# Self-attention scores as three half-precision products of 32 rows for two heads, two fills at a time on neighbouring row groups

## What was changed

- The queries (float32 before) and the keys are each split into a float16 value and a float16 remainder: ScalarE makes the queries' first part, VectorE the rest.
- The keys are no longer spread into eight blocks of one head each: a product covers the 32 rows of a couple of heads, with two key blocks in which the other head's 16 rows are zero.
- A fill's scores are three float16 products (first x first, remainder x first, first x remainder) for each couple of heads. Two fills that follow each other use neighbouring groups of 32 rows and are issued alternately, in two of four banks.
- Fills 0 to 3 now take two heads of each block of eight, so both query blocks are made before the first fill.
- The loops go by two fills: VectorE takes the maxima of both, then the transposed blocks of the two before; ScalarE does a fill's exponentials ahead of the copy of two fills earlier; TensorE issues scores, then weighing, then transposes.
- The side work (projection, normalisation, router of the first 128 tokens, first experts) is placed anew and uses bank 6 instead of 5.

The diff (the declaration of one more semaphore is left out):

```diff
         w_proj_sb = sb("w_proj_sb", [P, DC, D], F32)
         head_rows = sb("head_rows", [P, SH8], F32)
         diag4 = sb("diag4", [P, 4, P], BF16)
-        sq = sb("sq", [P, DC, N], F32)
+        sq_hi = sb("sq_hi", [P, DC, N], F16)
+        sq_lo = sb("sq_lo", [P, DC, N], F16)
+        sk_hi = sb("sk_hi", [P, 2, N], F16)
+        sk_lo = sb("sk_lo", [P, 2, N], F16)
+        pair_rows = sb("pair_rows", [P, 2], F32)
         sv_hi = sb("sv_hi", [P, NQ, SHD + 1], F16)
         sv_lo = sb("sv_lo", [P, NQ, SHD + 1], F16)
         smax = sb("smax", [P, FILLS, 4], F32)
...
 
         k_st_f32 = k_st[:, :, :].rearrange("p a m -> p (a m)").bitcast(F32)
         sp = k_st_f32[:, 0:FILLS * 512].rearrange("p (f n) -> p f n", n=512)
-        sk_blocks = k_st_f32[:, FILLS * 512:16 * 512].rearrange("p (h n) -> p h n", h=SH8)
         v_flat = v[:, :, :, :].rearrange("p t a n -> p (t a n)")
         yt = sb("yt", [P, DC, N], F32)
 
...
 
 
             if f < FILLS_0:
-                return f // 2, 0, 4 * (f % 2), 4, P
+                return 0, (2 * f, 2 * f + 1, SH8 + 2 * f, SH8 + 2 * f + 1), P
             f -= FILLS_0
-            return f // 4, 1, 2 * (f % 4), 2, 2 * P
+            return 1, (2 * f, 2 * f + 1), 2 * P
+
+        def fill_bank(f):
+
+            return (bank[0], bank[1], bank[2], bank[5])[f % 4]
 
         def gated(e):
 
...
 
             def take_queries(c, psum, made):
                 act.wait_ge(sproj_ready, made)
-                act.activation(sq[:, c, :], psum[:, 0:N], ACT.Copy, scale=S_SCALE).then_inc(sq_taken, 1)
+                act.activation(sq_hi[:, c, :], psum[:, 0:N], ACT.Copy, scale=S_SCALE).then_inc(sq_taken, 1)
 
             take_queries(0, kv_b[1], 2)
+            take_queries(1, kv_b[0], 3)
             for f in range(FILLS + 2):
+                if f < FILLS:
+                    _, heads, keys = fill(f)
+                    act.wait_ge(s_neg, f + 1)
+                    for h in range(len(heads)):
+                        last = act.activation(sp[:, f, h * keys:(h + 1) * keys],
+                                              fill_bank(f)[:, h * keys:(h + 1) * keys], ACT.Exp,
+                                              bias=sneg[:, f, h:h + 1])
+                    last.then_inc(s_exp, 1)
                 if f >= 2:
                     act.wait_ge(s_pt, f - 1)
                     act.copy(spt_of(f - 2)[0], bank[3 + f % 2][:, :]).then_inc(s_pt_hi, 1)
-                if f < FILLS:
-                    _, _, _, heads, keys = fill(f)
-                    act.wait_ge(s_neg, f + 1)
-                    for h in range(heads):
-                        last = act.activation(sp[:, f, h * keys:(h + 1) * keys],
-                                              bank[f % 3][:, h * keys:(h + 1) * keys], ACT.Exp,
-                                              bias=sneg[:, f, h:h + 1])
-                    last.then_inc(s_exp, 1)
-                if f == 1:
-                    take_queries(1, bank[2], 3)
             for s in range(TE):
                 act.wait_ge(h_ready, s + 1)
                 if s >= 2:
...
 
             dve.wait_ge(sproj_ready, 1)
             dve.wait_ge(consts, ALL_CONSTS)
-            for h0, h1, k0, k1 in ((0, SH8 // 2, 0, P), (SH8 // 2, SH8, 0, P), (0, SH8, P, N)):
-                dve.tensor_tensor(sk_blocks[:, h0:h1, k0:k1], repeated(max_b[0][:, k0:k1], h1 - h0),
-                                  head_rows[:, h0:h1].rearrange("p (h a) -> p h a", a=1).broadcast_to([P, h1 - h0, k1 - k0]),
+            link(dve.tensor_reduce(pair_rows[:, :], head_rows[:, :].rearrange("p (b a) -> p a b", a=2), AX_X, ALU.max))
+
+            def take_keys(k0, k1, made):
+                keys_psum = max_b[0][:, k0:k1]
+                dve.tensor_tensor(sk_hi[:, :, k0:k1], repeated(keys_psum, 2),
+                                  pair_rows[:, :].rearrange("p (h a) -> p h a", a=1).broadcast_to([P, 2, k1 - k0]),
                                   ALU.mult).then_inc(sk_ready, 1)
+                dve.wait_ge(sk_ready, made + 1)
+                for a in range(2):
+                    dve.scalar_tensor_tensor(sk_lo[:, a, k0:k1], keys_psum, pair_rows[:, a:a + 1], sk_hi[:, a, k0:k1],
+                                             ALU.mult, ALU.subtract).then_inc(sk_ready, 1)
+
+            def take_queries_lo(c, psum, made):
+                dve.wait_ge(sproj_ready, made)
+                dve.wait_ge(sq_taken, c + 1)
+                dve.scalar_tensor_tensor(sq_lo[:, c, :], psum[:, 0:N], S_SCALE, sq_hi[:, c, :],
+                                         ALU.mult, ALU.subtract).then_inc(sq_lo_ready, 1)
+
+            take_keys(0, P, 0)
+            take_queries_lo(0, kv_b[1], 2)
+            take_queries_lo(1, kv_b[0], 3)
+            take_keys(P, N, 3)
             dve.memset(sv_hi[:, :, SHD:SHD + 1], 1.0)
             dve.memset(sv_lo[:, :, SHD:SHD + 1], 0.0).then_inc(sproj_taken, 1)
             def take_values():
...
                 dve.tensor_tensor(sv_lo[:, :, 0:SHD], sv_psum, sv_hi[:, :, 0:SHD], ALU.subtract).then_inc(sproj_taken, 1)
 
             def negative_maxima(f):
-                heads = fill(f)[3]
+                heads = len(fill(f)[1])
                 dve.wait_ge(s_scores, f + 1)
-                link(dve.tensor_reduce(smax[:, f, 0:heads], bank[f % 3][:, :].rearrange("p (h k) -> p h k", h=heads),
+                link(dve.tensor_reduce(smax[:, f, 0:heads], fill_bank(f)[:, :].rearrange("p (h k) -> p h k", h=heads),
                                        AX_X, ALU.max))
                 dve.tensor_scalar(sneg[:, f, 0:heads], smax[:, f, 0:heads], -1.0, float(np.log(P_SCALE)),
                                   ALU.mult, ALU.add).then_inc(s_neg, 1)
...
                 link(ins)
                 link(dve.tensor_tensor(gates[:, h, :], first_gate[:, h, :], second_gate[:, h, :], ALU.add))
 
-            for f in range(FILLS + 2):
-                if f < FILLS:
-                    negative_maxima(f)
-                if f == 1:
+            for g in range(FILLS // 2 + 1):
+                if g < FILLS // 2:
+                    negative_maxima(2 * g)
+                    negative_maxima(2 * g + 1)
+                if g == 0:
                     take_values()
-                if f >= 2:
-                    take_transposes(f - 2)
-                if f == FILLS_0 + 3:
+                if g == 4:
+                    take_tile(yt, 0, bank[6], yt_psum, 1, yt_ready)
+                if g == 5:
+                    normalise_tile(0, NQ + 1)
+                if g >= 1:
+                    take_transposes(2 * g - 2)
+                    take_transposes(2 * g - 1)
+                if g == 3:
                     head_outputs(0)
-                if f == FILLS_0 + 4:
-                    take_tile(yt, 0, bank[5], yt_psum, 1, yt_ready)
-                if f == FILLS_0 + 5:
+                if g == 4:
                     dve.wait_ge(sproj_out, 1)
-                    add_and_measure(0, bank[5])
-                if f == FILLS_0 + 6:
-                    normalise_tile(0, NQ + 1)
-                if f == FILLS_0 + 7:
-                    take_tile(xt, 0, bank[5], xt3_psum, 1, xt3_ready)
+                    add_and_measure(0, bank[6])
+                if g == 5:
+                    take_tile(xt, 0, bank[6], xt3_psum, 1, xt3_ready)
             def gate_up(s):
                 dve.wait_ge(silu_ready, s + 1)
                 dve.tensor_tensor(gated(s), bank[s % 3][:, P:2 * P], act_h[:, s % 2, :], ALU.mult).then_inc(gated_ready, 1)
...
                 ins.then_inc(sproj_ready, 1)
 
             self_queries(0, kv_b[1])
-
-            def self_scores(f):
-                c, tile, h0, heads, nk = fill(f)
-                pe.wait_ge(sk_ready, min(f + 1, 2) if tile == 0 else 3)
-                pe.wait_ge(sq_taken, c + 1)
-                if f >= 3:
-                    pe.wait_ge(s_exp, f - 2)
-                pe.matmul(bank[f % 3][:, :], sq[:, c, tile * P:(tile + 1) * P], sk_blocks[:, h0:h0 + heads, 0:nk],
-                          start=True, stop=False)
-                diagonal = bank[f % 3][:, :].rearrange("p (h k) -> p h k", h=heads)[:, :, nk - P:nk]
-                pe.matmul(diagonal, ident_b[:, :], diag4[:, 0:heads, :], start=False, stop=True).then_inc(s_scores, 1)
+            self_queries(1, kv_b[0])
+
+            def self_scores(g):
+                tile, heads, nk = fill(2 * g)
+                pe.wait_ge(sk_ready, 3 if g == 0 else 6)
+                pe.wait_ge(sq_taken, DC)
+                pe.wait_ge(sq_lo_ready, DC)
+                if g >= 2:
+                    pe.wait_ge(s_exp, 2 * g - 2)
+                for half in range(len(heads) // 2):
+                    for m, (queries_part, keys_part) in enumerate(((sq_hi, sk_hi), (sq_lo, sk_hi), (sq_hi, sk_lo))):
+                        for f in (2 * g, 2 * g + 1):
+                            c, first = divmod(fill(f)[1][2 * half], SH8)
+                            r = slice(SHD * first, SHD * first + 2 * SHD)
```

(62 more changed lines are left out.)

## The computation

```python
qkv = layernorm(x) @ w_attn                      # 256 tokens, D = 256, HEAD_D = 16
q = qkv[..., :D].reshape(B, T, 16, 16).transpose(0, 2, 1, 3)
k = qkv[..., D:D + 16]                           # one head of keys for all
v = qkv[..., D + 16:]
att = einsum('bhqd,bkd->bhqk', q, k) / sqrt(16)
att = softmax(where(causal, att, -inf))
y = einsum('bhqk,bkd->bhqd', att, v)
x = x + y.reshape(B, T, D) @ w_proj
```

## Baseline

| | |
|---|---|
| time, median of 3 (lowest to highest) | 550.81 us (547.9 to 552.45) |
| the profiled execution's own time | 553.05 us |
| span of the profiled execution | 551.3 us |
| mean granted clock of TensorE | 0.981 |
| TensorE busy | 502.3 us (91%) |
| VectorE busy | 428.4 us (78%) |
| ScalarE busy | 376.1 us (68%) |
| GpSimd busy | 322.3 us (58%) |
| score products of self-attention (L1259), 24 instructions | 12.4 us busy |

### Profiler output for the unedited kernel

One profiled execution on the slowest core, in us unless ns is written; L12 is line 12 of the kernel. 1 busy time (PEld: TensorE's weight loads), 2 busy tenths in 40 slices (PEclk: granted clock), 3 DMA queues, 4 the chain that ended last, 5 costly groups with the idle time before them and its releaser, 6 DMA issues.

```text
span 551.3 us, 15883 instructions
## 1 busy us (share of the span) xinstructions
PE 502.3 (91%) x5678; PEld 391.6 (71%) x5678; DVE 428.4 (78%) x752; ACT 376.1 (68%) x707; POOL 322.3 (58%) x289
## 2 busy tenths in 40 slices
PE   3887999899987998999889999998999897789997
PEld 3455768776885687868766778677867786665796
DVE  6798388788874887888756896989678869968774
ACT  3564877887785777877767788778877785326511
POOL 7484856785676566855775578557855775400000
PEclk8998999999998999999989999999999999999999
DMA  8948842214220514051303222323231310000000
GB/s 206 237 109 209 239 113 58 61 31 124 59 59 12 127 34 93 20 136 37 87 14 87 58 64 65 90 55 72 55 102 43 82 46 1 2 1 2 1 1 20
DMA packets 25197, 40.14 MB, mean 73 GB/s; under 512 B 4528, under 2 KB 9392, under 8 KB 25136
## 3 DMA queue, kind: packets, MB, share of 16 engines
q1 hardware_dynamic: 25136, 39.23, 28.9%
HBM read 13.79 MB, written 0.26 MB: 25 GB/s over the span
## 4 chain that ended last, share of the span: by engine, by line
PE 72%; DVE 16%; issue 6%; DMA 2%; ACT 2%; SPq 1%; DVEq 0%; POOL 0%; ACTq 0%
PE bank L1028 12%; PE bank L1043 11%; PE bank L1057 9%; PE bank L1119 9%; PE bank L1103 9%; PE bank L1104 8%; PE bank L1129 4%; DVE max_part L684 3%; PE bank L1314 3%; DMA v<-in_ctx_tail 2%; DVE v L722 2%; DVE q_both L731 2%; DVE q_both L728 1%; PE bank L1322 1%; PE bank L1259 1%
## 5 line engine op out<-in xcount | busy, mean ns | idle before, releaser
L477 POOL TENSOR_TENSOR probs_lo<-probs,probs_hi 128x512 f16<-128x512 f32 x244 | 285.2, 1180 | 144.0 <-ACT probs_hi L530 130.0
L525 ACT ACTIVATE probs<-bank 128x512 f32<-128x512 f32 x256 | 153.4, 599 | 82.6 <-PE bank L1104 61.9
L684 DVE TENSOR_REDUCE max_part<-bank 128x1 f32<-128x512 f32 x256 | 165.5, 683 | 14.9 <-PE bank L1057 14.9
L1103 PE MATMUL bank<-q_both,k_st 128*128 128x256 f16 x512 | 128.2, 277 | 21.4 <-DVE q_both L738 15.5
L530 ACT ACTIVATE probs_hi<-bank 128x512 f16<-128x512 f32 x232 | 138.5, 597 | 0.0
L1104 PE MATMUL bank<-q_both,k_st 128*128 128x256 f16 x512 | 128.1, 276 | 0.0
L1119 PE MATMUL bank<-v,probs_hi 128*128 128x129 f16 x1024 | 100.5, 222 | 6.1 <-DVE probs_hi L818 6.1
L1119 PEld LDWEIGHTS bank<-v,probs_hi 128*128 128x128 f16 x1024 | 77.1, 99 | 31.8 <-DVE probs_hi L818 9.3
L1057 PE MATMUL bank<-k_hi,q_pad 128*128 128x512 f16 x256 | 94.6, 379 | 1.7 <-DVE max_part L684 1.3
L1129 PE MATMUL bank<-v,probs_lo 128*128 128x65 f16 x1024 | 71.6, 193 | 0.6 <-POOL probs_lo L477 0.4
L1103 PEld LDWEIGHTS bank<-q_both,k_st 128*128 128x128 f16 x512 | 50.3, 98 | 28.5 <-DVE q_both L738 12.0
(11 more groups left out here) (177 smaller groups left out, 781.2 us busy)
## 6 DMA issues: line engine op xcount, KB each, us to landing
k_st<-k_hi SPq DMA_DIRECT2D x128, 128.0 KB, 2.4
k_st<-k_lo SPq DMA_DIRECT2D x64, 128.0 KB, 2.4
kv_raw<-in_w_kv SPq DMA_DIRECT2D x9, 256.0 KB, 2.7
w_sb<-in_w SPq DMA_DIRECT2D x1, 1280.0 KB, 12.7
q_raw<-in_w_q SPq DMA_DIRECT2D x9, 128.0 KB, 2.5
probs<-in_ctx_main SPq DMA_DIRECT2D x2, 512.0 KB, 7.2
probs<-in_ctx_tail SPq DMA_DIRECT2D x4, 256.0 KB, 9.0
v<-in_ctx_main SPq DMA_DIRECT2D x2, 512.0 KB, 11.9
```

The costliest lines, as they stand in the source:

```text
L477: pool.tensor_tensor(probs_lo[:, t % PROBS, :], probs[:, t % PROBS, :], probs_hi[:, t % PROBS, :], ALU.subtract).then_inc(lo_ready, 1)
L525: act.activation(probs[:, t % PROBS, :], score_b[t % 2][:, :], ACT.Exp).then_inc(probs_ready, 1)
L684: dve.tensor_reduce(max_part[:, j % 4, j // 4:j // 4 + 1], banks[j % len(banks)][:, :], AX_X, ALU.max).then_inc(max_taken, 1)
L1103: pe.matmul(o, k_st[:, one, sl], q_stack(odd)[:, one, :], start=True, stop=False)
```

## A guess before measuring

The prediction took a ScalarE-VectorE loop of about 4.1 us for two fills as the bound, not TensorE. +2.4 us (loop), +0.8 us (emptying) and some 1.5 us sooner at the start were summed to +1.7 us: 552.2 us, between 548.5 and 556.

## On the chip

The edit cost 1.5% of the run time.

The changed kernel took 560.48 us (median of 4 runs, 558.36 to 564.04), the kernel before 549.65 us beside it. The two medians are 10.8 us apart. The ratio is 1.015, with a 95% interval of 1.0098 to 1.0203, which is about 8 us. (Every ratio with an interval in this document was computed over fast executions alone, and differs somewhat from the quotient of the medians beside it.) 552.2 us was predicted, with 548.5 to 556 as the range.

The account below looks back on a forecast made before the run.

Parts of the forecast that it names:

- slower loop over four couples: Self-attention, ScalarE and VectorE waiting on each other: about 4.1 us for two fills against 3.5, +2.4 us over four couples.
- emptying the pipeline: End of the self-attention loop, now drained by couples of fills: adds about 0.8 us.
- -1.5 us at the start: Start of the fills: exponentials of fill 2, late before because of the second query block, come some 1.5 us sooner.
- the products become cheap and the gain can't be had: TensorE's scores: at most 0.64 us a fill against 0.86, TensorE needing 1.2 to 1.5 us; the stage doesn't get that.
- splitting keys and queries: VectorE before the fills: this work about replaces that of the wide masked key blocks.
- the expert stage moves along unchanged: Expert stage behind self-attention: shifts with it, its own length the same.
- the clock as a rival of small chance: Idle TensorE gets a lower clock, expert products at half speed for 5 us or more: about 557 us; over 1% slower: 0.13.

## Afterwards

### Why the prediction was wrong

The kernel became slower by 1.5% (ratio 1.015; medians 549.65 and 560.48 us), where 552.2 us and a change within 1% were forecast. It works in "fills" of 512 columns of scores, taken two at a time; the forecast added up +2.4 us for a slower loop over four couples, +0.8 us for emptying the pipeline, -1.5 us at the start and nothing for TensorE's clock, 1.7 us in all. The main cause is the new order of the queues: with the old float32 products and the new order the self-attention stage (from VectorE's first operation on the keys to the last reciprocals of row sums) took 37.9 us, against 30.5 before and 38.5 changed, so that the new products add 0.6 us on top. With the new products and three moves in the queues (ScalarE's copy ahead of the exponentials, TensorE's transposes ahead of the weighing, those of the normalised tokens behind those of the fills) it took 32.9 us, and the whole kernel 553.75 us against 554.6 (ratio 1.002). Of the 8.0 us, about 4.8 are waits of the order at whole clock and 3.2 are TensorE's halved clock: those 3.2 are read from the run with idle time filled by unused products, in which the stage from the maximum of fill 4 on ran at whole clock. The costs of the order and of the products don't add up: with the new products in the old order the stage took 44.5 us, 14 more than before.

At whole clock the terms of the sum measured: -0.13 us up to the maximum of fill 4 instead of -1.5; +2.27 us from there to that of fill 10, where 0.6 a couple makes 1.8; +2.90 us on to the last remainder (VectorE's last subtraction) instead of 1.4, which is 0.6 for the last couple and 0.8; and -0.25 us behind it. That is 4.8 us, and the clock adds 3.2 where the sum had nothing. (Added to the 550.8 us before, the forecast's own 1.7 us also gives 552.5 and not 552.2.)

**Right: the products become cheap and the gain can't be had.** The forecast put a fill's three products at 0.64 us at most, and half of that if two row groups (neighbouring groups of 32 rows) overlap; at whole clock a fill's took 0.38 us. At half clock two products of 512 columns on neighbouring row groups took 0.40 to 0.43 us, as one alone did when the new products ran in the old order. That is full overlap.

The Trainium skill says of this, in "TensorEngine Tiling (Array Packing)", Key Properties, that different tiles can load weights and multiply in parallel, and that changing the tiling mode drains TensorE. The trace agrees with the first; for the second, the chain of waits of the changed kernel has two masks behind 32-row products at 0.32 us, at whole clock, where one mask took 0.11 us before. With the new products in the old order, at whole clock, a step from a 32-row product to a mask or back took 0.20 and 0.22 us, and one from product to product 0.11 us, all of 256 columns. That the extra 0.1 us is the drain is not shown by a run.

**Right: the loop.** The forecast closed a loop of 4.1 us for two fills between ScalarE and VectorE, since exponentials stand ahead of copies (of the transposed blocks) and two maxima ahead of two remainders (the subtractions behind the copies). Measured: 4.09 us, and about 4.1 with the old products. Its terms held too: 0.92 us from maximum to exponentials (0.93 forecast), 2.54 for two turns of exponentials and copy (2 x 1.27), 0.6 for the last subtraction. It costs 1.54 us from fill 4 to fill 8 and 0.7 us on to fill 10. Putting the copy first took 3.2 us off the stage (part of it clock), but the loop only fell to 3.57 us, because the copy then waited for TensorE's transposes, queued behind its weighing of the values.

**Wrong: "emptying the pipeline by couples adds about 0.8 us".** From the maximum of fill 10 to the last remainder the stage lost 3.6 us (5.54 to 9.18), 2.9 of them at whole clock. The forecast had no term for the side work in TensorE's queue. But its transposes of the normalised tokens (for the experts) stand ahead of those of fills 8 and 9, so TensorE idled 2.23 us for VectorE's normalisation, and ScalarE's copy of fill 8 waited 1.21 us. The copy of fill 10 then waited 2.25 us for transposes behind the weighing, at half clock. Moving the tokens' transposes behind took 2.1 us off that stretch.

**Wrong: "some 1.5 us sooner" at the start.** Counted from the keys, fill 2's exponentials did come 1.05 us sooner (7.54 us against 8.59). Part of the rest went to splitting keys and queries, which the forecast set equal to the work that it replaces: the first maximum started 4.29 us behind the first operation on the keys, 2.74 before. And by the maximum of fill 4 only 0.13 us was left (11.32 against 11.45), because that maximum stands in VectorE's queue behind two remainders, which waited for copies behind exponentials. With the copy first it was 10.04 us.

**Wrong: "the expert stage moves along unchanged", with the clock as a rival of small chance.** The forecast saw that an idle TensorE might lose its clock, priced that at 557 us, and gave a clearly slower time 0.13. TensorE ran 17 us at half clock, with the first experts' products in it. It cost 3.2 us: 0.75 us between the maxima of fills 8 and 10, 0.74 us from there to the last remainder and 1.71 us behind it. Most of the 17 us cost nothing, as ScalarE and VectorE set the pace: from the maximum of fill 4 to that of fill 8 passed 8.81 us with the change, mostly at half clock, and 8.81 us at whole clock, in the run with the idle time filled. From the end of the stage to the last VectorE operation both kernels took 28.0 us, so only the first experts' products, which run within the stage, were slowed.

**The clock has two causes, and one was missed altogether.** Partly idle time is the first: with the old products in the new order it fell only behind the wait for the tokens (TensorE busy 0.52, 1.31 and 0.78 us of three stretches of 2 us), for 6.8 us. The products are the second: in the old order, where TensorE was busy 10.00 of 10.00 us, it stayed at half clock for 27 us with the new products, and the kernel took 568.9 us against 554.51 (ratio 1.024), while the float32 products in that order kept the whole clock. There too the fall came behind some idle time (busy 0.91 of 2 us, 3 us earlier); what the run shows of the products is that the clock then stayed down under them. It came back once, during the 128-row products of the output projection. So the new products by themselves, one row group at a time, make this kernel slower by more than the whole change does. In the change less of that is seen, presumably because two row groups overlap, and because ScalarE and VectorE set the pace for most of it.

The Trainium skill, in "TensorE: Matmul & The Clock Gate", What's actually happening, says that the gate is set by "how busy the PE has been recently". By that rule alone a TensorE busy all through would have its whole clock back; the trace differs, as just told, and the measurement decides. The rule fits the falls behind idle time.

What stays open: no run has the new products at a whole clock throughout with the order put right, so what they could gain is not known. One couple in the run with three moves hints at it: 2.99 us at whole clock, where two fills took 3.5 us before and 3.79 us at half clock. And what about the new products keeps the clock down was not tried apart: their 32 rows, or the switches between them and the 128-row masks. The 17-column products of the weighing were there before, at whole clock.

### What to carry to other kernels

Where engines hand a tile round in a circle, write down for one turn what stands ahead of each wait in every queue: two engines that are each idle for a third of the time (VectorE was busy 3.31 and ScalarE 3.44 of 5 us), in a loop of 4.1 us where 2.99 us is reached with three moves, point to the order of the queues and not to a lack of speed. Work for another stage that waits for a late result must not stand ahead of what the loop needs (it cost 2.1 us here). And a TensorE product made short in rows, or idle time made on it, has to be priced with the granted clock, for whatever runs on it behind.

### What the runs showed of the hardware that wasn't expected

- TensorE was granted half its clock for 27 us on end while it was busy all the time, with three float16 products of 32 rows for each fill; with one float32 product of 128 rows in their place and the same order of the queues the clock was 1.00.
- Two products of 32 rows and 512 columns on neighbouring row groups, into two banks, took the time of one (0.40 to 0.43 us at half clock; about 0.22 us at whole clock).
- When the clock falls differs between kernels that are the same up to there: at about 491.8 us with the idle time filled, 5.0 us behind the first key operation and before anything was added, and at about 500.7 us with the change, 13.3 us behind it. One trace therefore doesn't tell what the clock costs in another execution.
